# Layer norms with variances in two banks, and the scores of an 8-feature attention issued four at a time

### What is the reference?

```python
def _layernorm(x, axis=-1, eps=1e-05):
    m = jnp.mean(x, axis=axis, keepdims=True)
    v = jnp.var(x, axis=axis, keepdims=True)
    return (x - m) / jnp.sqrt(v + eps)
...
def _L2_attn_ref(x, w_in, w_out):
    NUM_HEADS = 16
    ...
    B, L, E = x.shape
    H = NUM_HEADS
    D = E // H
    qkv = jnp.einsum('ble,fe->blf', x, w_in)
    q, k, v = jnp.split(qkv, 3, axis=-1)
    ...
    scores = jnp.einsum('bhqd,bhkd->bhqk', q, k) * scale
    scores = scores + alibi_bias(H, L)[None]
    attn = jax.nn.softmax(scores, axis=-1)
    ctx = jnp.einsum('bhqk,bhkd->bhqd', attn, v)
    ctx = ctx.transpose(0, 2, 1, 3).reshape(B, L, E)
    return jnp.einsum('ble,fe->blf', ctx, w_out)
...
x = x + _L1_ffn_ref(_layernorm(x, axis=-1), ...)
x = x + _L2_attn_ref(_layernorm(x, axis=-1), L2_attn_w_in, L2_attn_w_out)
x = x + _L2_xattn_ref(_layernorm(x, axis=-1), ...)
...
```

### What was edited?

The norm's three programs move into `norm_programs`. The sums of squares of groups 0 to 4 go to bank 0 and those of groups 5 to 7 to bank 1, in bands of 16 partitions and 400 columns. ScalarE takes the root of bank 0 right after it has squared group 5, and that of bank 1 at the end. VectorE takes each bank's reciprocal in four pieces of 100 columns, those of the first among its last centrings, those of the second among its first multiplications. The spreading products write to the banks that held the means. In the 8-feature attention the scores of the four steps of a sequence are issued one after another, once all four score banks have been read. The parameters `middle` and the returned `wait_done` are not used by any caller.

```diff
@@ -80,29 +80,110 @@
         eng.wait_ge(sem, n)
+def norm_programs(nc, G, st, src, dst, mean, var, gain=None, shift=None, given=None):
+    ROWS, SPLIT, QUARTER = 16, 5, GT // 4
+    square = [st.sb(f"square{j}", [128, GT]) for j in range(2)]
+    inverse = [st.sb(f"inverse{j}", [128, GT]) for j in range(2)]
+    first = st.sb("first", [128, 1])
+    mean_ready, centred, squared, var_ready, std_ready, inverted, spread, normed, scaled = (
+        st.sem(n) for n in ("mean_ready", "centred", "squared", "var_ready", "std_ready", "inverted", "spread", "normed", "scaled"))
+    def columns(g):
+        return slice(g * GT, (g + 1) * GT)
+    def part(g):
+        return 0 if g < SPLIT else 1
+    def tensor(pe, middle=None):
+        def mean_of(g):
+            after(pe, centred, g - 1)
+            nc.tensor.matmul(mean[g % 2][:, 0:GT], G["mean_mat"][:, :], src[:, columns(g)], start=True, stop=True).then_inc(mean_ready, 1)
+        mean_of(0)
+        mean_of(1)
+        for g in range(NG):
+            pe.wait_ge(squared, g + 1)
+            at = 128 - (g + 1) * ROWS
+            nc.tensor.matmul(var[part(g)][:, 0:GT], G["mean_band"][:, at:at + 128], square[g % 2][:, :], start=(g in (0, SPLIT)),
+                             stop=(g in (SPLIT - 1, NG - 1))).then_inc(var_ready, 1)
+            if g + 2 < NG:
+                mean_of(g + 2)
+            if g == 5 and middle:
+                middle()
+        pe.wait_ge(centred, NG)
+        for g in range(NG):
+            pe.wait_ge(inverted, 4 * (part(g) + 1))
+            if g >= 2:
+                pe.wait_ge(normed, g - 1)
+            nc.tensor.matmul(mean[g % 2][:, 0:GT], G["pick"][:, g, :], inverse[part(g)][:, :], start=True, stop=True).then_inc(spread, 1)
+    def scalar(act, middle=None):
+        def root(h):
+            act.wait_ge(var_ready, NG if h else SPLIT)
+            nc.scalar.activation(inverse[h][:, :], var[h][:, 0:GT], ACT.Sqrt, bias=G["eps"][:, :]).then_inc(std_ready, 1)
+        nc.scalar.activation(first[:, :], G["eps"][:, :], ACT.Sqrt)
+        for g in range(NG):
+            act.wait_ge(centred, g + 1)
+            after(act, var_ready, g - 1)
+            nc.scalar.activation(square[g % 2][:, :], dst[:, columns(g)], ACT.Square).then_inc(squared, 1)
+            if g == SPLIT:
+                root(0)
+        root(1)
+        if middle:
+            middle()
+        if gain is not None:
+            if given is not None:
+                act.wait_ge(*given)
+            for g in range(NG):
+                act.wait_ge(normed, g + 1)
+                nc.scalar.activation(dst[:, columns(g)], dst[:, columns(g)], ACT.Identity, bias=shift, scale=gain).then_inc(scaled, 1)
+    def vector(dve):
+        def centre(g):
+            dve.wait_ge(mean_ready, g + 1)
+            nc.vector.tensor_tensor(dst[:, columns(g)], src[:, columns(g)], mean[g % 2][:, 0:GT], ALU.subtract).then_inc(centred, 1)
+        def invert(h, n):
+            dve.wait_ge(std_ready, h + 1)
+            piece = inverse[h][:, n * QUARTER:(n + 1) * QUARTER]
+            nc.vector.reciprocal(piece, piece).then_inc(inverted, 1)
+        def multiply(g):
+            dve.wait_ge(spread, g + 1)
+            nc.vector.tensor_tensor(dst[:, columns(g)], dst[:, columns(g)], mean[g % 2][:, 0:GT], ALU.mult).then_inc(normed, 1)
+        for g in range(SPLIT + 1):
+            centre(g)
+        invert(0, 0)
+        centre(6)
+        invert(0, 1)
+        centre(7)
+        invert(0, 2)
+        invert(0, 3)
+        for g in range(4):
+            multiply(g)
+            invert(1, g)
+        for g in range(4, NG):
+            multiply(g)
...
+    return tensor, scalar, vector, wait_done
 def layer_norm(nc, name, G, src, dst, gain=None, shift=None, loads=(), given=None):
-    HALF, BANDS = GT // 2, 2 * NG
-    ROWS = 128 // BANDS
     with Stage(nc, name) as st:
-        mean = [st.ps(f"mean{j}", [128, BANK]) for j in range(2)]
-        var = st.ps("var", [128, BANK])
-        back = [st.ps(f"back{j}", [128, BANK]) for j in range(2)]
-        square = [st.sb(f"square{j}", [128, GT]) for j in range(2)]
-        inverse = st.sb("inverse", [128, HALF])
-        first = st.sb("first", [128, 1])
-        mean_ready, centred, squared, var_ready, std_ready, inverted, spread, normed, scaled = (
-            st.sem(n) for n in ("mean_ready", "centred", "squared", "var_ready", "std_ready", "inverted", "spread",
-                                "normed", "scaled"))
+        mean, var = ([st.ps(f"{n}{j}", [128, BANK]) for j in range(2)] for n in ("mean", "var"))
+        tensor, scalar, vector, _ = norm_programs(nc, G, st, src, dst, mean, var, gain, shift, given)
         block = st.ctx.enter_context(nc.Block())
-        def columns(g):
-            return slice(g * GT, (g + 1) * GT)
         @block.sync
         def _(sp):
@@ -112,58 +193,15 @@
         @block.tensor
         def _(pe):
-            def mean_of(g):
-                after(pe, centred, g - 1)
-                nc.tensor.matmul(mean[g % 2][:, 0:GT], G["mean_mat"][:, :], src[:, columns(g)],
-                                 start=True, stop=True).then_inc(mean_ready, 1)
-            mean_of(0)
-            mean_of(1)
-            for g in range(NG):
-                pe.wait_ge(squared, g + 1)
-                for u in (2 * g, 2 * g + 1):
-                    at = (BANDS - 1 - u) * ROWS
-                    m = nc.tensor.matmul(var[:, 0:HALF], G["mean_band"][:, at:at + 128], square[g % 2][:, u % 2 * HALF:(u % 2 + 1) * HALF],
-                                         start=(u == 0), stop=(u == BANDS - 1))
-                m.then_inc(var_ready, 1)
-                if g + 2 < NG:
-                    mean_of(g + 2)
-            pe.wait_ge(inverted, 1)
-            for g in range(NG):
-                after(pe, normed, g - 1)
-                for u in (2 * g, 2 * g + 1):
-                    m = nc.tensor.matmul(back[g % 2][:, u % 2 * HALF:(u % 2 + 1) * HALF], G["pick"][:, u, :], inverse[:, :],
-                                         start=True, stop=True)
-                m.then_inc(spread, 1)
+            tensor(pe)
         @block.scalar
         def _(act):
-            nc.scalar.activation(first[:, :], G["eps"][:, :], ACT.Sqrt)
-            for g in range(NG):
-                act.wait_ge(centred, g + 1)
-                after(act, var_ready, g - 1)
-                nc.scalar.activation(square[g % 2][:, :], dst[:, columns(g)], ACT.Square).then_inc(squared, 1)
-            act.wait_ge(var_ready, NG)
-            nc.scalar.activation(inverse[:, :], var[:, 0:HALF], ACT.Sqrt, bias=G["eps"][:, :]).then_inc(std_ready, 1)
-            if given is not None:
-                act.wait_ge(*given)
-            if gain is not None:
-                for g in range(NG):
-                    act.wait_ge(normed, g + 1)
-                    nc.scalar.activation(dst[:, columns(g)], dst[:, columns(g)], ACT.Identity, bias=shift, scale=gain).then_inc(scaled, 1)
+            scalar(act)
         @block.vector
         def _(dve):
-            for g in range(NG):
-                dve.wait_ge(mean_ready, g + 1)
-                nc.vector.tensor_tensor(dst[:, columns(g)], src[:, columns(g)], mean[g % 2][:, 0:GT],
-                                        ALU.subtract).then_inc(centred, 1)
-            dve.wait_ge(std_ready, 1)
-            nc.vector.reciprocal(inverse[:, :], inverse[:, :]).then_inc(inverted, 1)
-            for g in range(NG):
-                dve.wait_ge(spread, g + 1)
-                nc.vector.tensor_tensor(dst[:, columns(g)], dst[:, columns(g)], back[g % 2][:, 0:GT],
-                                        ALU.mult).then_inc(normed, 1)
+            vector(dve)
 def routed_experts(nc, name, G, norm, xT, xn, router, router_b, n_shared, normalise, w1, w2, n_exp, n_hidden, gated, b1, b2):
@@ -1500,7 +1538,8 @@
                 b, g = u // 4, u % 4
                 if g == 0 and b % GB == 0:
                     pe.wait_ge(fill_read, NUMBER["k", b // GB] + 1)
-                after(pe, t_ready, u - 3)
+                if g == 0:
+                    after(pe, t_ready, u)
                 j = b // GB % 2
                 nc.tensor.matmul(bps[g][0:S, 0:4 * S].rearrange("p (h n) -> p h n", n=S), qT[j][lanes(g), columns(b)],
                                  kT[j][lanes(g), :, columns(b)], start=True, stop=True).then_inc(s_full, 1)
@@ -1527,10 +1566,10 @@
             for n in range(3):
                 fill(n)
             pe.wait_ge(loaded_late, 16 * len(loads_late))
-            for s in range(-5, STEPS + 3):
-                if s % 2 and s + 5 < STEPS:
-                    scores(s + 5)
-                    scores(s + 6)
+            for s in range(-4, STEPS + 3):
+                if s % 4 == 0 and s + 4 < STEPS:
+                    for g in range(4):
+                        scores(s + 4 + g)
                 if 0 < s <= STEPS:
                     turn(s - 1)
                 if s % 4 == 0 and s // 4 in BEHIND:
@@ -2692,7 +2731,7 @@
```

(16 more changed lines are left out.)

### What did one profiled run look like?

One profiled execution on the slowest core, in us unless ns is written; L12 is line 12 of the kernel. 1 busy time (PEld: TensorE's weight loads), 2 busy tenths in 40 slices (PEclk: granted clock), 3 DMA queues, 4 the chain that ended last, 5 costly groups with the idle time before them and its releaser, 6 DMA issues. The chain is left out here.

```text
span 6629.1 us, 184907 instructions
## 1 busy us (share of the span) xinstructions
PE 6003.4 (91%) x74689; PEld 3825.1 (58%) x74689; DVE 4283.8 (65%) x10040; ACT 3830.2 (58%) x9376; POOL 1496.8 (23%) x1058
## 2 busy tenths in 40 slices
PE   7987999999999988999999999988878997899988
PEld 5654555555655654666666655555646555566664
DVE  6756888888455657777777634575345774666652
ACT  4763767776424654666666644485424774566652
POOL 1221111111101224334443200041011221222211
PEclk9997999999899997999999999878989999899998
DMA  0005556656110006555565311002522001878740
GB/s 27 1 1 164 163 163 174 169 157 169 45 60 14 2 27 184 158 156 158 162 170 159 97 50 37 17 2 79 186 76 75 2 2 51 247 242 243 236 144 14
DMA packets 293180, 709.13 MB, mean 107 GB/s; under 512 B 115354, under 2 KB 146728, under 8 KB 291712
## 3 DMA queue, kind: packets, MB, share of 16 engines
q1 hardware_dynamic: 289280, 689.13, 35.4%
q0 software_dynamic: 3072, 8.46, 0.5%
HBM read 438.82 MB, written 243.08 MB: 103 GB/s over the span
## 5 line engine op out<-in xcount | busy, mean ns | idle before, releaser
L1034 DVE CUSTOM_DVE_ANT_0 s4x_junk<-s4x_ps_ring,s4x_maskb 100x482 f32<-100x482 f32 (+1 forms) x1536 | 929.5, 656 | 274.8 <-PE s4x_ps_ring L756 241.4
L1037 DVE TENSOR_REDUCE s1x_seg_max<-s1x_ps_ring 100x1 f32<-100x482 f32 (+1 forms) x1536 | 909.4, 652 | 174.6 <-PE s1x_ps_ring L756 172.8
L920 ACT ACTIVATE s4x_p<-s4x_ps_sc 128x800 f32<-128x800 f32 x768 | 601.4, 836 | 122.5 <-PE s4x_ps_sc L809 121.4
L920 ACT ACTIVATE s1x_p<-s1x_ps_sc 128x800 f32<-128x800 f32 x768 | 599.0, 836 | 65.4 <-PE s1x_ps_sc L809 64.9
L1037 DVE TENSOR_REDUCE s10x_seg_max<-s10x_ps_ring 100x1 f32<-100x482 f32 (+1 forms) x768 | 460.7, 652 | 246.9 <-PE s10x_ps_ring L756 231.4
L756 PE MATMUL s1x_ps_ring<-s1x_kst,s1x_qmax 48*100 48x482 bf16 (+1 forms) x1536 | 413.4, 401 | 47.3 <-DVE s1x_seg_max L1037 20.7
L756 PE MATMUL s4x_ps_ring<-s4x_kst,s4x_qmax 48*100 48x482 bf16 (+1 forms) x1536 | 342.9, 395 | 21.5 <-DMA s4x_kst<-k_parts 18.0
L827 PE MATMUL s1x_ps_zps<-s1x_p,s1x_v 128*32 128x100 f32 x12288 | 346.4, 254 | 0.0
L827 PE MATMUL s4x_ps_zps<-s4x_p,s4x_v 128*32 128x100 f32 x12288 | 344.1, 252 | 0.3 <-issue 0.3
L920 ACT ACTIVATE s10x_p<-s10x_ps_sc 128x800 f32<-128x800 f32 x384 | 299.3, 835 | 50.7 <-PE s10x_ps_sc L809 50.3
L974 POOL TENSOR_TENSOR s1x_krest<-s1x_k 128x1444 f32<-128x1444 f32 x32 | 93.8, 2932 | 932.9 <-ACT s1x_k L868 932.9
(11 more groups left out here) (667 smaller groups left out, 13676.3 us busy)
## 6 DMA issues: line engine op xcount, KB each, us to landing
k_parts<-s1x_k SPq DMA_DIRECT2D x192, 384.0 KB, 6.5
s1x_kst<-k_parts SPq DMA_DIRECT2D x256, 288.0 KB, 4.7
k_parts<-s4x_k SPq DMA_DIRECT2D x192, 384.0 KB, 6.7
s4x_kst<-k_parts SPq DMA_DIRECT2D x256, 288.0 KB, 4.7
k_parts<-s10x_k SPq DMA_DIRECT2D x192, 384.0 KB, 5.3
s10x_kst<-k_parts SPq DMA_DIRECT2D x128, 576.0 KB, 6.1
s7xa_ctx<-in_ctx SPq DMA_DIRECT2D x32, 768.0 KB, 4.2
s1x_ctx<-in_ctxT SPq DMA_DIRECT2D x32, 722.0 KB, 7.2
```

What stands on the lines that cost most here:

```text
L920: nc.scalar.activation(p[g % NP][:, :, :], sc[g % 2][:, :, 0:4 * S], ACT.Exp, scale=scale).then_inc(exp_done, 1)
L1034: nc.vector.tensor_tensor_reduce(junk[((3 * pair + sg) * X + x) % 2][:, 0:w], bank[0:S, 0:w], maskb[bj][:, at:at + w], 1.0, -3.0e38, ALU.a ...
L1037: nc.vector.tensor_reduce(top, bank[0:S, 0:w], AX.X, ALU.max).then_inc(ring_dve, 1)
```

### How fast was the old version?

| what | us |
|---|---|
| median of 3 runs | 6624.7 |
| lowest, highest | 6621.35, 6634.77 |
| the profiled execution, its own time | 6630.79 |
| span of the profiled execution | 6629.1 |
| TensorE busy | 6003.4 (91%) |
| VectorE busy | 4283.8 (65%) |
| ScalarE busy | 3830.2 (58%) |
| GpSimd busy | 1496.8 (23%) |
| mean granted clock of TensorE, share of full speed | 0.954 |

### What happened to the run time?

Run time stayed within half a per cent, down by 0.47%.

| | us |
|---|---|
| before, median of 7 runs | 6624.7 (6618.23 to 6635.9) |
| after, median of 7 runs | 6601.14 (6582.23 to 6603.17) |
| ratio after / before | 0.9953, 95% interval 0.9939 to 0.9967 |
| profiled execution after: its own time, span | 6582.23, 6580.2 |
| mean granted clock of TensorE, before and after | 0.954, 0.962 |

The kernel became 0.47% faster (0.33 to 0.61%); 6642 us, slower, had been forecast.

What follows compares the result with a forecast made beforehand. It took each norm to be bounded by a chain of waits, and ScalarE's 217.61 us of work in 258 to limit the attention's gain. +25 - 2 - 6 = +17 gave 6642 us, range 6614 to 6662.

Steps and rivals of the forecast that it cites:

- the step on the attention: 8-feature attention: a pack of four scores replaces two pairs, saving about 0.37 us of TensorE in each of 32 batches; -6 us.
- The feared cost: 8-feature attention: the pack now waits for all four banks and stands ahead of a transpose; no separate size given.
- the step on the norms: Seventeen layer norms: eight reciprocal pieces in VectorE's order end each norm's chain 1.5 us later, 25 us in all.
- The 2 us forecast there: Kernel start: the copies of pick fall from sixteen to eight, half of 4.15 us; -2 us.
- The opposite case: Low-clock attention gains 25 us from the shorter pack, shorter centring rounds leave norms only 0.5 us longer; about 6606 us.

### Why was the prediction wrong?

**What it said, and what came.** It forecast 6642 us, 0.26% slower: +25 us from seventeen norms of 1.5 us more each, -2 at the start, -6 in the 8-feature attention. The kernel took 6601.1 us, ratio 0.9953 (0.9939 to 0.9967). Two terms of the sum failed, one in its sign and one in its size.

**The main cause of the gain: four scores side by side.** With the new issue of scores alone, on the old norms, the kernel took 6607.43 us against 6632.3 on the same chip, ratio 0.9964 (0.9949 to 0.998), 24 us; with the new norms alone 6626.93, ratio 0.9991 (0.9981 to 1.0001). The scores of four steps use four separate strips of 32 lanes of the array. Issued next to one another they take 0.93 us together; a pair takes 0.92. At the lower clock it is 1.67 us against 1.66. A sequence therefore costs TensorE one pair's time instead of two, and its score time in the stage fell from 78.6 to 37.5 us. With the same place in the program and the same wait, but transposes between the two pairs, the score time was back at 76.4 us, the stage took 299.8 us instead of 250.8 and the kernel was slower than before (ratio 1.0015, 1.0004 to 1.0027): the order and the later wait alone do not give the gain. How much of this loss came from the second pair's start behind the transposes was not separated. The Trainium skill, "TensorE: Matmul & The Clock Gate", section "Part 3: Packing small matmuls — row/col tiling", says that products whose operands lie in different strips of 32 rows overlap, so that four take little longer than one. The trace agrees for four against two: 0.93 against 0.92 us.

**Where the step on the attention failed.** It took the price of a pack, the four scores of a sequence issued together, from the old stage's first four scores, 1.47 us, and so saw 0.37 us saved per sequence where 2 x 0.92 - 0.93 = 0.91 us are saved at the full pace. That row was a single case at the stage's first scores, and the trace of before shows what it was: 1.13 us of it ran at a granted clock of 0.50, the lower level, and 0.34 us at 1.00. The first pack of the new kernel, at the same place, ran at 1.00 throughout and took 0.93 us. A pair at the full clock and a four that ran mostly at half of it were set side by side as if their clocks were the same.

**What bounded the stage.** The prediction held that ScalarE's 217.6 us of work in 258 leaves only a part of the scores' saving to be gained, and counted 6 us. A part it was, but a larger one: that share is an average over two kinds of stretches. At the lower clock, 150.2 of the 284 us before, TensorE was busy for 148.6 us and ScalarE for 120.6, so there TensorE was the limit; at the full clock neither was busy throughout. VectorE's wait for transposes fell from 55.7 to 13.9 us, ScalarE's from 26.2 to 7.4, and ScalarE is now at work for 226 of 250.8 us. The feared cost, a pack that waits for all four banks, is real: TensorE waits there 29.8 us. But it waits while the others have work: the stage became shorter all the same.

**The clock's part stays open.** The granted clock in the stage was 0.74 before, 0.84 after, 0.80 with the scores alone and 0.71 with transposes between the two pairs; TensorE's other instructions, unchanged, took 17 us less at 0.84. The same stage code took 260.3 us at 0.80 and 250.8 at 0.84. The lower level lasted 150.2 us before and 81.9 after. So part of the gain came with a higher clock; no run separates why it was higher, or how much of the 24 us would remain at an unchanged clock.

**Where the step on the norms failed.** "Each norm is 1.5 us longer" was a sum of row lengths along VectorE's chain, read from the norm ahead of the 8-feature attention. In that norm of the new kernel the tail, from the end of the sixth centring to the last multiplication, measured 13.7 us, where the forecast had 14.9 (its terms add up to 14.8): four pieces of the reciprocal and two centrings 3.64 instead of 4.1, four multiplications with four pieces 4.51 instead of 5.3, the other terms within 0.15 each. Instructions that follow one another on VectorE without a wait overlap: a multiplication of 0.51 to 0.57 us and a piece of 0.77 took 1.11 to 1.18 from the start of one multiplication to the start of the next. That norm became 0.2 us longer, not 1.5.

**And it was carried to seventeen norms from one.** In the norm that the sum was read from, the old spreading products ran at full pace. In ten of the other sixteen they began at half pace, 0.33 us apart instead of 0.17, after TensorE had stood idle for 1.96 us during root and reciprocal; those took 23.4 us and more where that one took 22.0. It was the only one of the seventeen at full pace from its first product to its last: the other six began at half pace, their first four products 3.0 us long instead of 1.58, and took 23.5 to 24.4 us. The new norm has its first spreading products ready earlier, TensorE stands idle for at most 0.79 us at a time ahead of and among them, none of them ran at half pace, and it took 22.2 us (23.0 with a scaling at its end) where its first products ran at full pace too. The ten norms that had been hit became 9.8 us shorter together, the other seven 0.5. With the new norms alone the kernel gained about 6 us, with zero just inside the interval, where 25 us of loss had been forecast.

With five spare products put into the old norm's wait, the idle time was 0.27 us, none of the seventeen ran at half pace, the old norm took 21.99 us and the kernel was 11 us faster (ratio 0.9984, 0.9974 to 0.9993). So the two banks shorten no chain: the old norm, kept busy, is 0.2 us shorter than the new one. What they gained was a TensorE without the pause of 1.96 us. Which norms are hit varies: with the scores alone changed, the norm's code as before, it was ten again, but that of stage 6 among them (23.4 us). The Trainium skill, "TensorE: Matmul & The Clock Gate", section "Part 1: The HAM clock gate (the "warmup" mystery)", says that the clock follows how busy the engine has lately been and that one kernel shows different counts of slow products from run to run. The traces agree: half pace followed the idle 1.96 us in ten of seventeen norms and the 0.27 in none, and with the same norm code the norm of stage 6 had no slow instruction among its 32 spreading ones in the one trace and nine in the other.

**The start.** The 2 us forecast there came: sixteen copies, 4.15 us together, became eight, 2.06, and the first norm began 2.3 us earlier (in two other traces with the new start, 1.3 and 2.0).

**The opposite case** named in the prediction, 6606 us, has the kernel's time nearly right, and its 25 us from the low-clock half of the attention are near the 24 measured with the scores alone. Its other half, shorter centring rounds with a norm still 0.5 us longer, is not what happened: the rounds ahead of the sixth centring kept their time (it starts 8.0 us after the first product in both), and the norms became shorter and not longer. That the sum came so close is in part luck.

### What carries over to other kernels?

Small products in different strips of the array should be issued with nothing between them, even at the price of a later wait: price the whole pack from a run of the same instructions, at the same granted clock as the pair it is held against, and in the stretches where TensorE is the one that never idles. Chains on one in-order engine are summed by the distance between starts, not by the rows' lengths. A chain read from one call of a function is to be looked at in several calls before it is multiplied, and where TensorE stands idle in each of them, the pace of its first products afterwards is part of the price.

### What was not expected of the hardware?

After an idle time of 1.95 to 1.96 us, alike in all seventeen calls of the old norm, TensorE's products went on at the half level (1.2 instead of 2.4 GHz) in ten; after 0.27 us in none. And low stretches came with TensorE busy throughout: between 4288 and 4320 us of the trace of before its granted clock was 0.50, the lower level, with 16.00 of 16 us busy in each half. With less work for TensorE in the same stage, 192.2 us busy instead of 250.3, the granted clock was higher, 0.84 instead of 0.74; no run here shows why.
